# Idle products after a normalisation in two uneven parts, and the first gate and up products of the gated experts ahead of the router

### Which function is being tuned?

```python
logits = jnp.einsum('btc,ec->bte', x, router_w)
top_vals, top_idx = jax.lax.top_k(logits, TOP_K)
gates = jax.nn.sigmoid(top_vals)
w_full = jnp.zeros((N, E), dtype=x.dtype).at[jnp.arange(N)[:, None], sel].add(gw)
gu = jnp.einsum('nc,ech->neh', xf, gate_up_w)
gate, up = jnp.split(gu, 2, axis=-1)
h = jax.nn.silu(gate) * up
out_all = jnp.einsum('neh,ehc->nec', h, down_w)
moe = jnp.einsum('ne,nec->nc', w_full, out_all).reshape(Bb, Tt, C)
sg = jnp.einsum('btc,sc->bts', x, shared_gate_w)
su = jnp.einsum('btc,sc->bts', x, shared_up_w)
shared = jnp.einsum('bts,cs->btc', jax.nn.silu(sg) * su, shared_down_w)
return moe + shared
```

### Which lines change?

The idle products come in two parts as before. The first part now has 10 + 3 * (NT - early) // 2 of them (13 with six statistics made early, 22 with none), where it had 24 or 18; the second, begun when the statistics are gathered, has 16, where it had 24 or 18. In the gated experts unit 0's gate and up products come ahead of the router's, and each half of them waits only for its own half of x_feat. ScalarE makes unit 0's silu before the exponential of the routing, and VectorE unit 0's hidden tiles before the routing's steps.

```diff
-    def on_tensor(self, pe, idle=0):
+    def on_tensor(self, pe):
         core = self.core
         self.begin_turns()
-        for part in range(2 if idle else 0):
+        for part, idle in enumerate((10 + 3 * (NT - self.norm.early) // 2, 16)):
             if part:
                 pe.wait_ge(*self.steps(self.norm.gathered()))
             for _ in range(idle):
@@ gated_experts
                     for h in range(2):
+                        if n == 0:
+                            entry.features(pe, h)
                         cols = x_feat[:, h * HALF:(h + 1) * HALF]
@@
-                entry.on_tensor(pe, 24)
+                entry.on_tensor(pe)
+                gate_and_up(0)
                 pe.wait_ge(*loaded(16))
-                entry.features(pe)
                 routing.logits_on_tensor(pe)
-                gate_and_up(0)
                 for n in range(units):
                     gate_and_up(n + 1)
                     down(n)
@@
                 entry.on_scalar(act)
-                routing.on_scalar(act)
                 for n in range(units):
+                    if n == 1:
+                        routing.on_scalar(act)
                     for h in range(2):
@@
                 entry.tokens(dve)
+                hidden(0)
                 routing.on_vector(dve)
-                hidden(0)
                 for n in range(units):
@@ linear_attention, rwkv_mixer, reshaped_attention
-                entry.on_tensor(pe, 18)
+                entry.on_tensor(pe)
```

### Where does the old version spend its time?

The page is one execution under the profiler, slowest core; times in us unless marked ns, Lnnn a source line. Parts: engine busy times, 40 slices in busy tenths (PEclk is TensorE's granted clock), DMA queues, the critical chain, the costliest instruction groups (busy, mean ns, idle before and its releaser), DMA issues. The chain is left out here.

```text
span 1438.7 us, 20986 instructions
## 1 busy us (share of the span) xinstructions
PE 1188.0 (83%) x8063; PEld 669.2 (47%) x8063; DVE 908.5 (63%) x1682; ACT 522.0 (36%) x827; POOL 188.0 (13%) x130
## 2 busy tenths in 40 slices
PE   5799997956556556899899936999989699997997
PEld 4445565322112113333577714446666345665664
DVE  3675667579999998655522296765448754554445
ACT  1464222443332232344343322553227444342221
POOL 0100000116665653000000001000000110000000
PEclk8899998879999999999999966899999999999999
DMA  2611012103343341700111004301110100000010
GB/s 58 151 27 33 28 40 65 62 19 122 140 146 129 142 139 62 165 1 2 39 35 40 15 8 105 73 1 45 39 45 2 56 0 2 1 2 23 28 39 26
DMA packets 61907, 77.46 MB, mean 54 GB/s; under 512 B 6689, under 2 KB 50345, under 8 KB 61810
## 3 DMA queue, kind: packets, MB, share of 16 engines
q1 hardware_dynamic: 61810, 76.14, 18.4%
HBM read 65.90 MB, written 10.22 MB: 53 GB/s over the span
## 5 line engine op out<-in xcount | busy, mean ns | idle before, releaser
L2533 PE MATMUL ps<-mb_hc,ident 128*128 128x512 f32 x256 | 126.1, 616 | 99.0 <-DVE mb_hc L2690 98.9
L2437 POOL TENSOR_TENSOR mb_dbu<-mb_du,mb_b_row 128x1024 f32<-128x1024 f32 x64 | 149.0, 2348 | 142.7 <-DMA mb_b_row<-L1a_bc 82.0
L1211 DVE TENSOR_REDUCE sa_mx<-ps 128x4 f32<-128x1024 f32 x96 | 116.5, 1223 | 68.3 <-PE ps L1008 67.7
L2682 DVE TENSOR_TENSOR_SCAN ps<-ps,mb_dbu 128x1024 f32<-128x1024 f32 x64 | 147.1, 2298 | 8.1
L1464 DVE TENSOR_TENSOR ff_hid<-ff_gate,ps 128x512 f32<-128x512 f32 x104 | 71.5, 688 | 116.1 <-PE ps L1413 99.7
L1138 ACT ACTIVATE sa_probs<-ps 128x1024 f32<-128x1024 f32 x96 | 98.3, 1024 | 101.7 <-PE ps L1043 101.7
L2612 ACT ACTIVATE ps<-mb_delta,mb_a 128x1020 f32<-128x1020 f32 x64 | 71.4, 1115 | 172.1 <-DVE ps L2682 169.3
L1451 ACT ACTIVATE ff_gate<-ps 128x512 f32<-128x512 f32 x104 | 62.0, 597 | 194.1 <-PE ps L1409 194.1
L2533 PEld LDWEIGHTS ps<-mb_hc,ident 128*128 128x128 f32 x256 | 43.6, 189 | 180.5 <-DVE mb_hc L2690 148.3
L1425 PEld LDWEIGHTS ps<-ff_ring,ff_hid 128*128 128x128 f32 x832 | 100.6, 192 | 23.4 <-issue 23.2
L1409 PE MATMUL ps<-x_feat,ff_ring 128*128 128x512 f32 x208 | 108.8, 605 | 0.0
(11 more groups left out here) (349 smaller groups left out, 1875.2 us busy)
## 6 DMA issues: line engine op xcount, KB each, us to landing
mb_b_row<-L1a_bc SPq DMA_DIRECT2D x32, 512.0 KB, 4.8
mb_c_row<-L1a_bc SPq DMA_DIRECT2D x32, 512.0 KB, 4.0
ne_ring<-in_L1f_mats SPq DMA_DIRECT2D x8, 512.0 KB, 3.6
ff_ring<-in_L0f_units SPq DMA_DIRECT2D x18, 192.0 KB, 2.3
ff_ring<-in_L3f_units SPq DMA_DIRECT2D x18, 192.0 KB, 2.3
ff_ring<-in_L2f_units SPq DMA_DIRECT2D x16, 192.0 KB, 2.4
sa_rows<-L0x_copies SPq DMA_DIRECT2D x12, 192.0 KB, 4.0
sa_rows<-L1x_copies SPq DMA_DIRECT2D x12, 192.0 KB, 4.1
```

The lines of the kernel that those rows point to most:

```text
L1211: dve.tensor_reduce(mx[:, u % 2, 2 * p:2 * p + 2, :].rearrange("p a t -> p (a t)"), ps[:, 2 * p:2 * p + 2, :].rearrange("p a (t k) -> p (a ...
L2437: pool.tensor_tensor(dbu[:, k % INPUTS, :], du[:, n // N, h, :], b_row[:, n % 2, :], ALU.mult)\
L2533: last = pe.matmul(ps[:, 4 + 2 * h + n, :], core.ident[:, :], hc[:, h, n * HALF:(n + 1) * HALF], start=False, stop=k // 2 % N == N - 1)
L2682: dve.tensor_tensor_scan(way(HS, r), way(DA, r), way(dbu[:, k % INPUTS, :], r), 0.0, ALU.mult, ALU.add)\
```

### How fast was the old version?

| what | value |
|---|---|
| time, median of 3 runs | 1439.11 us (1437.21 to 1441.53) |
| profiled execution: time, span | 1441.8 us, 1438.7 us |
| TensorE (PE) busy | 1188.0 us (83%) |
| VectorE (DVE) busy | 908.5 us (63%) |
| ScalarE (ACT) busy | 522.0 us (36%) |
| mean granted TensorE clock | 0.936 of full speed |
| idle products, L284 | 264, 219 ns median |
| gate products, L1409 | x208, 108.8 us |
| up products, L1413 | x208, 108.0 us |
| down products, L1425 | x832, 100.8 us |

### What was expected?

Gated stages were taken as bound by TensorE, without idle time behind the router's products. Earlier start 3.3, idle products 0.5 and clock 1.3 sum to 5.1 us, from 1439.1 to 1434.0 us, range 1429.5 to 1438.3.

### What happened to the run time?

The edit hardly moved the run time (-0.41%).

| | before | changed |
|---|---|---|
| median of 8 runs | 1439.42 us | 1434.46 us |
| range | 1437.21 to 1444.51 us | 1431.89 to 1435.08 us |
| profiled execution: time, span | 1441.8 us, 1438.7 us | 1433.35 us, 1431.3 us |
| PE, DVE, ACT busy | 1188.0, 908.5, 522.0 us | 1175.9, 908.0, 525.6 us |
| mean granted clock | 0.936 | 0.939 |

The ratio of the times is 0.9959, with a 95% interval of 0.9946 to 0.9972: the change saves 0.4%, 5.9 us of 1439.4, between 4.0 and 7.8. The ratios here come from all fast runs of both kernels and not from the two medians, which differ by 5.0 us.

What follows compares the result with a forecast made beforehand.

Steps and rivals of the forecast that it cites:

- an earlier start in three gated stages: Gated entries: gate and up products start on the first half of x_feat, 1.1 us earlier in each of three, 3.3 us.
- fewer idle products: Second gated stage: 29 instead of 48 idle products end about 1.3 us earlier, of which about 0.5 us is left.
- the clock: Behind the gated entries: 5.2 us lost to a low clock; a sparse stretch 1.1 us shorter brings 1.3 us back.
- the moved routing costs nothing: Gated stages: VectorE's routing chain and one more ScalarE table load move behind the first hidden tile, counted as nothing.
- the way to a slower kernel: Second gated and other entries: fewer idle products lower the clock, 3 us in each of three, about 1444 us; slower: 0.05.

### Why was the prediction right in its total and too low on the clock?

The forecast was 1434.0 us, the sum of 3.3 us for an earlier start in three gated stages, 0.5 us for fewer idle products and 1.3 us for the clock. Measured were 1434.46 us against 1439.42, a ratio of 0.9959 (0.9946 to 0.9972). That the total came so near is in part luck: the clock gave back some 5 us behind the gated entries, almost four times its term, and about 2.3 us were lost in other stages, for which the forecast had no term.

**The main cause** is the order at the gated experts' entry, unit 0's gate and up products ahead of the router's. With the old numbers of idle products and the new order the kernel took 1432.52 us against 1440.04 (0.9939, interval 0.9922 to 0.9957); with the new numbers and the old order 1443.65 us (1.0016, interval 1.0005 to 1.0026), slower. The order works in two ways, by an earlier start and by the clock, and the clock is the larger.

**The earlier start.** The forecast was 1.1 us in each of three gated stages. In the first, gate products start 4.83 us after the stage begins, where the router's products had started 5.76 us after it: 0.93 us. The forecast let the products start at the very end of the first copy; they start 0.25 us behind it. In the second and third gated stages, with unit 0's products made to wait for both copies, each stage took 0.99 us more (92.95 against 91.96 us, and 111.79 against 110.80), at a full clock behind the entry. So the start gave 2.9 us in all. In the second gated stage it needs the new numbers of idle products: with the old ones the order gave only 0.50 us there (92.85 against 93.35 us). The idle products, at 1.2 GHz at first, ended late and pushed the two copies of x_feat together: in the kernel before they ran back to back in 1.07 us, so there was little to run under. It was right that the moved routing costs nothing: the router's chain and one more table load sit behind the first hidden tile, and TensorE's work behind the entry shows no gap (6.80 us busy in 6.80 from the first gate products on, and 20.00 in the 20 us after that). Each table load took 1.28 us; the Trainium skill's "ScalarE: Activation LUTs", section "What ACT_TABLE_LOAD costs", says about 1283 ns, and this trace agrees.

**The clock was the mis-sized term.** Between the idle products and the stage's first real products TensorE has a sparse stretch: eight transposes, made as VectorE delivers the tiles, and a wait for the copies into x_feat (in the first gated stage 2.12 us busy of 2.89). The forecast saw that 5.2 us were lost behind the first and third gated entries ((1 - 0.56) x 7.8 and (1 - 0.68) x 5.4 us) and expected 1.3 us back, because that stretch gets shorter; it did not say how the 1.3 followed. All of it came back: the granted clock is 1.00 there, and the first gated stage went from 107.02 to 102.69 us, the third from 113.55 to 110.80. Of these 4.33 and 2.75 us about 1.0 each is the start; the rest, 3.3 and 1.7, is the clock at 2.4 instead of 1.2 GHz. That filling the sparse stretch is enough to keep the clock up there was shown by doing so: with idle products between the transposes and behind them, in the old order and with the router's products at the same 5.77 us into the stage, the clock stayed full and the two stages were 3.04 and 1.64 us shorter. Waiting for both copies in the new order made the sparse stretch 1.0 us longer and brought the clock down to 0.57 over 4.0 us of the first gated stage, which cost 1.7 us beside the later start; in the third gated stage the same wait left it at 1.00. So a sparse stretch is needed for the fall in these stages, as far as the runs show, but it does not always bring it. The Trainium skill's "TensorE: Matmul & The Clock Gate", section "What's actually happening", says that the throttled clock is the default and activity releases it; the run with the filled gap agrees, as more activity alone kept the clock at 1.00.

**The idle products.** The forecast had them end 1.3 us earlier in the second gated stage, with 0.5 us left of that. They ended 1.06 us earlier after the stage's start (3.30 us, before 4.36). Where nothing else came earlier, with both copies still awaited, the stage was 0.40 us shorter than before (92.95 against 93.35 us); with the start on half of x_feat it was 1.39 us shorter, against the forecast's 1.1 + 0.5. What the forecast named only as the way to a slower kernel, a clock that falls behind the second gated entry too, did happen with the new idle products and the old order: that stage then took 96.30 us instead of 93.35, at 0.56 over its first 7.8 us of real products. The forecast had put such a loss at 3 us in each of three stages; it came in one. Its cause is open: in that kernel alone the clock was full under the idle products of that entry and fell behind them, where before it was low under them and full behind. In the first and third gated stages fewer idle products changed nothing (107.02 and 113.56 us with the old order, before 107.02 and 113.55).

**What was given back.** 8.5 us were won in the gated stages and 6.1 remain at the end of the profiled execution, the first two stages aside. The reshaped attention took 1.50 us more: for 3.4 us the clock was low, and where that had fallen on the normalisation and its idle products before, it now fell on the first real ones (0.54 over 3.52 us). The normed experts took 0.40 us more, with the clock at 0.74 over their first 20 us instead of 0.83. So the clock as a whole gave about 5.0 - 1.9 = 3.1 us net against 1.3 forecast, the start and the second gated stage about 2.0 + 1.4 = 3.4 against 3.8, and small losses took some 0.4 more.

**What stays open.** First, whether the new numbers of idle products, given the order, help or harm in the whole: the two kernels' intervals (0.9939 with 0.9922 to 0.9957 for the old numbers, 0.9959 with 0.9946 to 0.9972 for the new, and 0.9948 with 0.9928 to 0.9968 for the new ones again) overlap, and from the first gated stage to the end both traces took 1297.2 us, with 0.9 us moved from the second gated stage to the reshaped attention. The 1.9 us between their medians may lie in the first two stages, 131.19 against 134.12 us, with the granted clock at 0.83 and 0.57 between 20 and 40 us. No code differs there, and what sets that clock was not tried. The three kernels with 0.83 there were run together on one chip, and the two run later on another chip had 0.57, so the chip is not excluded. Second, what decides at which entry a sparse stretch lets the clock fall (with both copies awaited it fell behind the first gated entry and not behind the third), and why other stages lost time.

### What carries over to other kernels?

When TensorE waits for a result that comes in parts, let it start on the first part with its longest products, and put the short ones (a router, a gate) behind them: that fills the wait and can also keep the clock up on the work that follows, which here was worth about 5 us in two stages, against 2.9 us in three for the start itself. Idle products that end ahead of sparse transposes and a wait did not keep the clock up, 48 of them no more than 29 (107.02 us in the first gated stage with both); one between the transposes and 16 behind them did (103.98 us). Judge such a change stage by stage, on equal cuts of the traces: the whole time also holds low clocks of stages that the change does not touch, and the first two of them alone took 130.95 to 135.39 us from kernel to kernel.

### What did the runs show of the hardware that was not expected?

- Where the clock falls can repeat: two traces of the changed kernel agree within 0.12 us in every stage, low stretches included. It need not do so in every run: with the gap filled, five of twelve runs took 1440.8 to 1442.5 us at a mean clock of 0.930 or 0.931 and seven took 1434.2 to 1436.8 at 0.934 to 0.941. And the same instructions (the reshaped attention) took 74.05 us in one program and 72.76 in another, as the low stretch came on the real products or on the idle ones; the two were traced on different chips.
- A gain in the clock in one place can be gone at the end. In the one trace with the gap filled, of a run of the five, two gated stages won 4.7 us, and two attention stages of unchanged code lost 4.3 us at clocks of 0.95 and 0.94 instead of 0.97 and 0.96. Whether the one brings the other is not shown.
- TensorE need not be idle for the clock to fall: in the first gated stage before the change it was busy for 2.12 of the 2.89 us from the first transpose to the router's products, with one wait of 0.77 us, and the clock was 0.56 over the 7.8 us behind that.
